# Layer 3's spread of the routing weights as one rounded matmul over 72 rows

## The chip, the cores and the metric

One core of one Trainium2 chip. The metric is device time in microseconds of one execution of the whole program; before the change the median of 3 runs is 439.09 us (438.92 to 439.54).

## The reference, cut to what matters

Four layers, each `x = x + ffn(cond(x))`, over `x` of 64 x 32 x 512. The change lies in the feed-forward part of the third layer (`L2` in the names of the inputs), and the spread that it rewrites is the einsum that makes `p_mix`:

```python
z = jnp.einsum('btd,dr->btr', x, A)                      # rank 32
logits = (1 - GAMMA) * H_slice / H_scale + GAMMA * delta_slice / d_scale
probs = jax.nn.softmax(logits, axis=-1)
topk_vals, _ = jax.lax.top_k(probs, TOP_K)
mask = jax.nn.sigmoid((probs - topk_vals[..., -1:]) / SOFT_TOPK_TEMP)
weights = probs * mask
weights = weights / (jnp.sum(weights, axis=-1, keepdims=True) + 1e-09)
weights_full = jnp.repeat(weights, N_GRAM, axis=1)
p_mix = jnp.einsum('bte,er->btr', weights_full, LiMEs)   # 8 weights to 32 ranks
delta = jnp.einsum('btr,ro->bto', z * p_mix, Bmat) * scaling
return H + delta
```

## The kernel before, in words

The 2048 rows of `x` are 16 tiles of 128 rows (NT), held in SBUF; four tiles make a group (G = 4, so NG = 4 groups). Every engine has a program of its own whose order is written out by hand, and the engines meet through counting semaphores; each engine takes its instructions in order. In the code layers are counted from 0, so the layer with the routing weights has number 2 there and the last one number 3.

Large matmuls keep fp32 precision by splitting. A value is rounded to fp32r (the `hi` part, made by ScalarE with a copy), the remainder is subtracted from it (the `lo` part, made by VectorE or POOL), and TensorE adds three one-pass products, `hi*hi`, `lo*hi` and `hi*lo` (`mm3`, lines 1138 to 1142).

The part around the change, for each group `i`:

- `turn_w` (line 1552, TensorE) transposes the weights of the group's four tiles into PSUM, 8 rows by 512 columns. For group 0 that is done after `apply_w2(2, 3)`'s first half, for groups 1 to 3 together after `apply_w2(3, 2)`.
- `mix_w_sb` (line 568, ScalarE) copies them to the tile `w2T` in SBUF, 8 x 512 a group.
- `mix_limes` (line 1557, TensorE) spreads them: one fp32 matmul of the table `LiMEs` (8 rows, three times 32 columns side by side, in `cst`) and `w2T` gives `p_mix` in PSUM, 96 rows by 512 columns, that is three copies of 32 ranks.
- `scale_z` (line 1081, VectorE) multiplies it with `z`, `zp_hi` (line 572, ScalarE) rounds the product, `zp_lo` (line 1087, VectorE) puts the remainder into the middle 32 rows.
- `deltas` (line 1561, TensorE) multiplies it with the split `Bmat`, 98 rows, four one-pass matmuls a group, and `add_delta` (line 1092, VectorE) adds the four results to `x`.

After the additions of a group comes `mix(3, i)` (line 1393, TensorE), the per-batch channel mix of the last layer: 128 small matmuls from `x`. Its result is given a bias (one of the four banks by VectorE at line 841, three by ScalarE at line 516), is transposed by VectorE (line 853), rounded by ScalarE (`mix_y_hi`, line 520) and split by VectorE (`mix_y_lo`, line 855). Then `apply_w3` (line 1597) multiplies it with the last layer's weight.

The order of each engine is this. ScalarE (lines 584 to 600): `w3_hi` twice, `mix_w_sb(0)`, `w3_hi` twice, `zp_hi(0)`, `mix_y(3, 0)`, `mix_w_sb(1)`, `mix_y_hi(3, 0)`, `mix_w_sb(2)`, `mix_w_sb(3)`, `zp_hi(1)`, and then groups 1 to 3. VectorE (lines 1097 to 1131): `w3_sum(2)`, `split_b`, `w3_sum(3)`, `scale_z(0)`, an `add_to_x`, `zp_lo(0)`, and so on; for group 1 `mix_y_lo(3, 0)`, `add_to_x(2, 3, 2)`, `add_to_x(2, 3, 3)`, `scale_z(1)`, `zp_lo(1)`. TensorE (lines 1568 to 1625): `turn_w(0)`, `merge_w3(3)`, `mix_limes(0)`, half of `apply_w2(2, 3)`, ..., `deltas(0)`, ..., `mix(3, 0)`, ..., `turn_w(1)` to `turn_w(3)`, `apply_w2(3, 3)`, `mix_limes(1)`, and then for each group `apply_w3` with `deltas(i + 1)`, `mix(3, i + 1)` and `mix_limes(i + 2)` between its phases.

POOL (lines 648 to 654) waits for the last convolution, sets two rows of the tile `ZP` to 1, and then waits for `bm_hi` to make the remainder of `Bmat` (`bm_lo`). ScalarE's convolution rounding and `slice_copy` (lines 544 to 556) and VectorE's `slices` (lines 951 to 960, first called at line 984) come earlier, in the third layer itself.

Of the kernel before, what the change touches and what calls it, by code (L numbers as in the profile page):

```python
# [31 lines left out]
P = 128  # L32
# [36 lines left out]
def build(nc, t_in, out, scratch, scratch_agg, scratch_bias):  # L69
    ctx = ExitStack()  # L70
    with ctx:
        def sb(name, shape, dt=F32):
            return ctx.enter_context(nc.sbuf_tensor(name, shape, dt))
# [16 lines left out]
        def over(name, shape, at, room_at, room, dt=F32):  # L90
            size = 4
            for n in shape[1:]:
                size *= n
            assert at + size <= room
            return nc.alloc_sbuf_tensor_at(name, shape, dt, offset=room_at + at)

        def over_wb(name, shape, at):

            return over(name, shape, at, WB_at, 4 * 4 * D * 4)

        def over_st(name, shape, at):

# [2 lines left out]
        def over_up(name, shape, at, dt=F32):  # L105
# [9 lines left out]
        raw_up = over_wb("raw_up", [P, 4, D], 24 * KB)  # L115

        z2 = over_wb("z2", [ZS, NT * P], 0)
        w2T = over_wb("w2T", [E2, NG, G * P], 8 * KB)
        zp = over_wb("zp", [ZS, NG, G * P], 16 * KB)
        w3_raw = over_wb("w3_raw", [P, 4, D], 24 * KB)  # L120

# [45 lines left out]
        kq0 = sb("kq0", [P, R, E0])  # L167
        KQ1 = sb("kq1", [P, R, 2 * E1], F32R)
        SL = sb("slice_w", [P, R, SLICES], F32R)
        bias3 = sb("bias3", [P, D])  # L170
        act_table = sb("act_table", [1, 1])
        att_nm = sb("att_nm", [B, 2])
# [35 lines left out]
            sct_ps sct_sb sc1_ps sc1_sb top_a took_a top_b took_b top_neg gate_exp gate_sum gate_ready  # L208
            z_ps zg_f zt_ps zt_hi zt_lo
            sl_zero sl_ps sl_sb sl_low z_low z2_sb z2_copies anc_ps anc_sb sl_top sl_diag max_ps max_all anc_eps anc_inv  # L210
            lg_step lg_exp lg_sig w_ready wT_ps wT_sb pm_ps zp_ready zp_hi zp_lo ones2_set bm_hi bm_lo bm_m bm_ready delta_ps delta_new
            e3_ready b3_ready w3_ps w3_f w3_hi w3_lo""".split()
        s = {n: sem(n) for n in NAMES}

# [11 lines left out]
        def mix_bank(i):  # L226

            return (1, 0, 1, 2)[i]
# [133 lines left out]
        def _(act):  # L362
# [113 lines left out]
            def conv_layer(layer, i):  # L476
                for r in range(R):
                    conv_y_hi(layer, i, r)


            def slice_copy(i):
                act.wait_ge(s["sl_ps"], i + 1)
                if i:

                    act.wait_ge(s["sl_sb"], i)
                copy(sl_lo[ZS:SLICES, 0:G * P // 2], pb[0][2 * Z2:2 * Z2 + 2 * E2, 1:G * P:2], ACT.Copy).then_inc(s["sl_low"], 1)
                if i:

                    act.wait_ge(s["z2_sb"], i)
                copy(sl_lo[0:Z2, :], pb[0][Z2:2 * Z2, :], ACT.Copy).then_inc(s["z_low"], 1)  # L490
# [51 lines left out]
                    mix_y_hi(1, i + 1)  # L542

            conv_layer(2, 0)
            slice_copy(0)
            conv_layer(2, 1)
            z2_copy(0)
# [19 lines left out]

            def mix_w_sb(i):
                act.wait_ge(s["wT_ps"], i + 1)
                copy(w2T[:, i], pb[mix_bank(i)][0:E2, :], ACT.Copy).then_inc(s["wT_sb"], 1)  # L570

            def zp_hi(i):
                if i:
# [29 lines left out]
        @block.gpsimd  # L603
        def _(pool):
            for j in range(CG):
                per_row = t_in["cst"][j * CO:(j + 1) * CO, C_FSIDE:C_FSIDE + 1].unsqueeze(0).broadcast_to((P // CO, CO, 1))
                pool.dma_start(fside[:, j:j + 1], per_row, allow_slow_non_contiguous=True).then_inc(s["fside_in"], 16)

            nc.gpsimd.memset(SL[:, :, 2 * Z2 + 2 * E2:ZS].bitcast(F32), 0.0).then_inc(s["sl_zero"], 1)

            def lo(dst, v, hi):

                return nc.gpsimd.tensor_tensor(dst, v, hi.bitcast(F32), ALU.subtract)  # L613

            def raw_lo(j, raw, c):
                pool.wait_ge(s["raw_hi"], 4 * j + c + 1)
                lo(WA[j][1][:, c], raw[:, c, :], WA[j][0][:, c]).then_inc(s["raw_lo"], 1)

            def h_lo(i):
                for c in range(4):  # L620
                    pool.wait_ge(s["h_hi"], 4 * i + (c + 1))
                    lo(ST[1][:, c], F[:, c], ST[0][:, c]).then_inc(s["h_lo"], 1)

            def stage_lo(w, i, slot, n):
                pool.wait_ge(s["stage_hi"], n)
                lo(w[1][:, bass.ds(i, 1), :].rearrange("p a n -> p (a n)"), stage[:, slot],
                   w[0][:, bass.ds(i, 1), :].rearrange("p a n -> p (a n)")).then_inc(s["stage_lo"], 1)


            for c in range(4):  # L630
                pool.wait_ge(s["raw_hi"], c + 1)
                lo(worg[1][:, c], raw_org[:, c, :], worg[0][:, c]).then_inc(s["org_lo"], 1)
            for c in range(4):
                raw_lo(1, raw_dn, c)
            for c in range(4):
                raw_lo(2, raw_up, c)
            h_lo(0)
            for j, w in enumerate((a1, b1)):
                stage_lo(w, 0, j, j + 1)
            with pool.Fori(1, NG) as i:  # L640
                h_lo(i)
                for j, w in enumerate((a1, b1)):
                    stage_lo(w, i, j, 2 * i + (j + 1))

            with pool.Fori(0, NG) as i:
                stage_lo(w2, i, 0, i + (2 * NG + 1))

            pool.wait_ge(s["y_ps"], 3 * NT)
            nc.gpsimd.memset(ZP[ZS:ZS + 2, :].bitcast(F32), 1.0).then_inc(s["ones2_set"], 1)

            pool.wait_ge(s["bm_hi"], 1)
            pool.wait_ge(s["ones2_set"], 1)
            lo(BM[2 * Z2:ZS, :], bmat[2 * Z2:ZS, :], BM[2 * Z2:ZS, :]).then_inc(s["bm_lo"], 1)
            pool.wait_ge(s["bm_lo"], 1)


            def add_bias(i):

                pool.wait_ge(s["y_ps"], upto(3, i, G - 1))
                for t in range(G):  # L660
                    nc.gpsimd.tensor_tensor(x_tile(i, t), x_tile(i, t), bias3[:, :], ALU.add).then_inc(s["bias3_added"], 1)  # L661

            for c in range(4):
                pool.wait_ge(s["w3_hi"], c + 1)
                lo(w3[1][:, c], w3_raw[:, c], w3[0][:, c]).then_inc(s["w3_lo"], 1)
            pool.wait_ge(s["b3_in"], 80)
            add_bias(0)
            with pool.Fori(1, NG) as i:
                add_bias(i)
# [3 lines left out]
        def _(dve):  # L673
# [268 lines left out]
            def split_b():  # L942


                ts(bmat_t[ZS:ZS + 2, :], BM[ZS:ZS + 2, :].bitcast(F32), cst[ZS:ZS + 2, C_LO:C_LO + 1], None, ALU.mult).then_inc(s["bm_m"], 1)
                dve.wait_ge(s["bm_m"], 1)
                stt(BM[ZS:ZS + 2, :], bmat[ZS:ZS + 2, :], cst[ZS:ZS + 2, C_LO + 1:C_LO + 2], bmat_t[ZS:ZS + 2, :], ALU.mult, ALU.add)\
                    .then_inc(s["bm_ready"], 1)


            def slices(i):

                def pairs(v):
                    return v.unsqueeze(2).broadcast_to((2 * E2, G * P // 2, 2))

                dve.wait_ge(s["sl_low"], i + 1)
                stt(sl_ring[ZS:SLICES, :].rearrange("p (j two) -> p j two", two=2), pairs(pb[0][ZS:SLICES, 1:G * P:2]),
                    cst[ZS:SLICES, C_SB:C_SB + 1], pairs(sl_lo[ZS:SLICES, 0:G * P // 2]), ALU.add, ALU.add).then_inc(s["sl_sb"], 1)
                dve.wait_ge(s["z_low"], i + 1)
                tt(z2[0:Z2, i * (G * P):(i + 1) * (G * P)], pb[0][0:Z2, :], sl_lo[0:Z2, :], ALU.add).then_inc(s["z2_sb"], 1)  # L960
# [17 lines left out]
            def conv2_turn(i):  # L978

                dve.wait_ge(s["y_hi"], upto(2, i - 1, R - 1))  # L980
                for j in range(CG):
                    conv_turn(2, i, j)

            slices(0)
            slice_max(0)
            anchors(0)
# [62 lines left out]
            def w3_sum(c):  # L1049

                dve.wait_ge(s["w3_ps"], c + 1)
                tt(w3_raw[:, c], pb[w3_bank(c)][:, :], w3_raw[:, c], ALU.add).then_inc(s["w3_f"], 1)
# [25 lines left out]
            then(nc.vector.reciprocal(lgs[:, 3], lgs[:, 2]))  # L1078
            tt(lg[:, 0], lg[:, 7], per_tile(lgs[:, 3]), ALU.mult).then_inc(s["w_ready"], 1)

            def scale_z(i):

                dve.wait_ge(s["pm_ps"], i + 1)
                dve.wait_ge(s["z2_copies"], 2 * i + 2)
                stt(zp[:, i], pb[limes_bank(i)][0:ZS, :], 0.5, z2[:, i * G * P:(i + 1) * G * P], ALU.mult, ALU.mult).then_inc(s["zp_ready"], 1)
# [11 lines left out]
            w3_sum(2)  # L1097
            dve.wait_ge(s["bm_hi"], 1)
            split_b()
            w3_sum(3)  # L1100
            scale_z(0)
            add_to_x(2, 2, 1)
# [7 lines left out]
            mix_turn(3, 0)  # L1110
            add_to_x(2, 3, 1)
            mix_y_lo(3, 0)
            add_to_x(2, 3, 2)
            add_to_x(2, 3, 3)
            scale_z(1)
# [19 lines left out]
        def _(pe):  # L1135
# [420 lines left out]

            def mix_limes(i):
                pe.wait_ge(s["wT_sb"], i + 1)
                mm(pb[limes_bank(i)][0:ZS, :], cst[0:E2, C_LIMES:C_LIMES + ZS], w2T[:, i, :], start=True, stop=True).then_inc(s["pm_ps"], 1)

            def deltas(i):

# [7 lines left out]
            turn_w(0)  # L1570
            pe.wait_ge(s["w3_f"], 1)
            merge_w3(3)
            mix_limes(0)
            apply_w2(2, 3, phases=range(2, 4))
            apply_w2(3, 0, phases=range(2))
# [158 lines left out]
```

## Time and profile before

| | |
|---|---|
| median of 3 runs | 439.09 us (438.92 to 439.54) |
| the profiled execution | 440.03 us |
| its span, first to last instruction | 438.2 us |
| TensorE busy | 425.9 us, 97% |
| VectorE busy | 258.9 us, 59% |
| ScalarE busy | 122.8 us, 28% |
| POOL busy | 80.8 us, 18% |
| mean granted clock of TensorE | 0.984 |

Times in the views are microseconds from the span's start. In a line of the timeline the first number is the start, the second the duration (of all instructions merged into the line), then come the engine, the line of the code, the operation, `output<-inputs`, the shapes, and the count; brackets give the idle time of the engine before it and what ended it. For a matmul the shape `8*96 8x512` means a stationary operand of 8 rows and 96 columns and a moving one of 8 rows and 512 columns. Ends of matmuls are modelled, so what they cost is read from start to start. PE is TensorE, DVE VectorE, ACT ScalarE. The granted clock is a share of the full 2.4 GHz.

### The profile page before, as it was taken

What the parts mean: (1) busy time and instruction counts of PE and PEld (TensorE: products, weight loads), DVE (VectorE), ACT (ScalarE), POOL (GpSimd) and SP (SyncE); (2) the same over time, 40 slices, a digit from 0 to 9 for tenths busy, and PEclk for the clock granted to TensorE, in tenths of its full rate; (3) what the DMA queues carried; (4) which work ended last, traced back from release to release, by engine and by line L of the source; (5) the groups of instructions that cost most, each with busy time, mean ns of one, the idle gap of its engine ahead of it and who ended that gap; (6) DMA issues with size and microseconds to landing.
All of it is one profiled execution on the core that took longest, in us unless ns stands there. A gap on an engine that the chain in (4) does not pass through costs nothing.

```text
span 438.2 us, 8998 instructions
## 1 busy us (share of the span) xinstructions
PE 425.9 (97%) x3640; PEld 318.5 (73%) x3640; DVE 258.9 (59%) x571; ACT 122.8 (28%) x293; POOL 80.8 (18%) x71
## 2 busy tenths in 40 slices
PE   8899999999999999999999999999999999999996
PEld 5574868868787887878878788765765658677685
DVE  3830556129026413486566765765869887777772
ACT  2444121122032014124223332311404433353240
POOL 2442530150042024010000100100000143143140
PEclk9896899999999999999999999999999999999999
DMA  8992340004001001001202014138630000011222
GB/s 272 346 368 68 84 126 21 0 15 131 0 0 49 0 0 26 1 1 60 62 17 84 22 52 129 41 100 311 137 97 2 1 0 2 1 73 49 89 82 96
DMA packets 31700, 33.06 MB, mean 75 GB/s; under 512 B 5798, under 2 KB 22566, under 8 KB 31144
## 3 DMA queue, kind: packets, MB, share of 16 engines
q1 hardware_dynamic: 31248, 31.98, 23.5%
q8 instruction: 27, 0.44, 0.4%
q10 hardware_dynamic: 288, 0.57, 0.4%
q14 instruction: 9, 0.07, 0.1%
q0 software_dynamic: 128, 0.00, 0.0%
HBM read 23.63 MB, written 8.91 MB: 74 GB/s over the span
## 4 chain that ended last, share of the span: by engine, by line
PE 80%; DVE 13%; ACT 2%; issue 2%; DMA 2%; SPq 1%; DVEq 0%; ACTq 0%
PE bank L1140 21%; PE bank L1142 19%; PE bank L1141 19%; PE bank L1151 5%; PE bank L1399 3%; DMA xf<-in_x 2%; PE bank L1419 2%; PE bank L1541 2%; ACT F L516 1%; PE bank L1353 1%; DVE y_lo L859 1%; DVE y_all L699 1%; DVE gate L899 1%; DVE x L718 1%; DVE F L692 1%
## 5 line engine op out<-in xcount | busy, mean ns | idle before, releaser
L1140 PE MATMUL bank<-wa_hi,y_hi 128*128 128x512 f32 x192 | 78.7, 410 | 0.0
L1142 PE MATMUL bank<-wa_hi,y_lo 128*128 128x512 f32 x192 | 75.5, 393 | 0.0
L1141 PE MATMUL bank<-wa_lo,y_hi 128*128 128x512 f32 x192 | 75.4, 393 | 0.0
L1140 PEld LDWEIGHTS bank<-wa_hi,y_hi 128*128 128x128 f32 x192 | 36.4, 190 | 15.5 <-issue 5.1
L1142 PEld LDWEIGHTS bank<-wa_hi,y_lo 128*128 128x128 f32 x192 | 36.3, 189 | 7.9
L1141 PEld LDWEIGHTS bank<-wa_lo,y_hi 128*128 128x128 f32 x192 | 36.4, 190 | 7.1 <-issue 0.2
L613 POOL TENSOR_TENSOR st_lo<-F,st_hi 128x512 fp32r<-128x512 f32 x16 | 20.6, 1291 | 94.4 <-ACT st_hi L406 94.4
L718 DVE TENSOR_TENSOR x<-bank,x 128x512 f32<-128x512 f32 (+1 forms) x48 | 32.0, 677 | 9.7 <-PE bank L1142 9.6
L734 DVE TENSOR_TENSOR F<-bank,coef 128x512 f32<-128x512 f32 x16 | 11.1, 691 | 38.1 <-PE bank L1142 38.1
L692 DVE TENSOR_TENSOR F<-bank,ctx_b 128x512 f32<-128x512 f32 x28 | 17.4, 683 | 26.6 <-PE bank L1151 26.6
L516 ACT ACTIVATE F<-bank,bias_t 128x128 f32<-128x128 f32 x80 | 21.5, 393 | 41.2 <-PE bank L1399 38.5
L375 ACT ACTIVATE y_hi<-y_all 128x512 fp32r<-128x512 f32 x28 | 15.3, 619 | 56.7 <-DVE y_all L699 56.7
L661 POOL TENSOR_TENSOR x<-x,bias 128x512 f32 (+1 forms) x16 | 20.2, 1292 | 40.1 <-PE bank L1399 40.1
L1140 PE MATMUL bank<-y_hi,wa_hi 128*128 128x512 f32 x64 | 26.7, 417 | 0.0
L1140 PE MATMUL bank<-wb_hi,st_hi 128*128 128x512 f32 x64 | 26.1, 408 | 0.0
L1141 PE MATMUL bank<-y_lo,wa_hi 128*128 128x512 f32 x64 | 26.0, 407 | 0.0
L1142 PE MATMUL bank<-y_hi,wa_lo 128*128 128x512 f32 x64 | 25.9, 404 | 0.0
L1140 PE MATMUL bank<-wb_hi,y_hi 128*128 128x512 f32 x64 | 25.6, 400 | 0.0
L1140 PE MATMUL bank<-wa_hi,st_hi 128*128 128x512 f32 x64 | 25.4, 397 | 0.0
L1142 PE MATMUL bank<-wb_hi,st_lo 128*128 128x512 f32 x64 | 25.1, 392 | 0.0
L1142 PE MATMUL bank<-wb_hi,y_lo 128*128 128x512 f32 x64 | 25.0, 391 | 0.0
L1141 PE MATMUL bank<-wb_lo,st_hi 128*128 128x512 f32 x64 | 25.0, 391 | 0.0
(196 smaller groups left out, 751.7 us busy)
## 6 DMA issues: line engine op xcount, KB each, us to landing
xf<-in_x SPq DMA_DIRECT2D x16, 256.0 KB, 5.3
x<-in_x SPq DMA_DIRECT2D x4, 1024.0 KB, 17.2
scratch_x<-x SPq DMA_DIRECT2D x16, 256.0 KB, 2.2
xf<-scratch_x SPq DMA_DIRECT2D x16, 256.0 KB, 3.9
out_x<-x SPq DMA_DIRECT2D x16, 256.0 KB, 2.0
x<-in_worg SPq DMA_DIRECT2D x1, 1024.0 KB, 7.5
raw_dn<-in_lora_dn SPq DMA_DIRECT2D x1, 1024.0 KB, 11.4
raw_up<-in_lora_up SPq DMA_DIRECT2D x1, 1024.0 KB, 13.9
```

The lines of the kernel that those rows point to most:

```text
L375: copy(y_hi[:, r, :], y_all[:, r, :], ACT.Copy).then_inc(s["y_hi"], 1)
L516: last = copy(F[:, b, t * P:(t + 1) * P], pb[b][:, t * P:(t + 1) * P], ACT.Identity, bias=bias_t[:, layer // 2, batch:batch + 1])
L613: return nc.gpsimd.tensor_tensor(dst, v, hi.bitcast(F32), ALU.subtract)
L661: nc.gpsimd.tensor_tensor(x_tile(i, t), x_tile(i, t), bias3[:, :], ALU.add).then_inc(s["bias3_added"], 1)
L692: tt(F[:, j].rearrange("p (n m) -> p n m", n=GB), pb[j][:, :].rearrange("p (n m) -> p n m", n=GB), ctx_b[:, layer // 2, j, bass.ds(i * GB, ...
L718: tt(xt, pb[4 + t][:, :], xt, ALU.add).then_inc(s["x_new"], 1)
L734: tt(F[:, c].rearrange("p (b o) -> p b o", b=GB), pb[(c + 2) % 4][:, :].rearrange("p (b o) -> p b o", b=GB), coef[:, c, :].unsqueeze(2).br ...
L1140: mm(out, lh, rh, start=first, stop=False, skip_group_check=True)
L1141: mm(out, lh, rl, start=False, stop=False, skip_group_check=True)
L1142: return mm(out, ll, rh, start=False, stop=last, skip_group_check=True)
L1151: last = mm(pb[j][32 * q:32 * q + 32, :].rearrange("p (t b m) -> p t b m", t=G, b=TB), w[rows, d, :], xf[rows, :, :, d + 32 * q:d + 32 * q ...
L1399: last = mm(pb[b][32 * q:32 * q + 32, t * P:(t + 1) * P].rearrange("p (r m) -> p r m", r=R), agg[rows, i * G + t, :], x[rows, i * G + t, : ...
```

## The change

The spread's fp32 matmul over 8 rows becomes one fp32r matmul over 72 rows. The new stationary tile `limes_r` has the rounded table in rows 0 to 7 and 32 to 39 and the table's remainder in rows 64 to 71; the moving tile `w2T` becomes 72 rows high, with the rounded weights in rows 0 to 7 and 64 to 71 and their remainder in rows 32 to 39. All other rows are 0. So one pass sums high times high, high times low and low times high.

ScalarE copies (and rounds) the table twice, after `conv_layer(2, 0)`, and in `mix_w_sb` copies the weights twice instead of once. VectorE subtracts the table's remainder ahead of `slices(0)`, and a new `w2T_lo(i)` makes the remainder of the weights: for group 0 between `split_b` and `w3_sum(3)`, for groups 1 to 3 together after `mix_y_lo(3, 0)`. POOL sets both tiles to 0, `limes_r` at the start and `w2T` ahead of `bm_lo`. `mix_limes(i)` now waits, through `wT_sb`, for VectorE's `w2T_lo(i)` instead of for ScalarE's copy.

```diff
--- before.py
+++ after.py
@@ -94,9 +94,9 @@
             assert at + size <= room
             return nc.alloc_sbuf_tensor_at(name, shape, dt, offset=room_at + at)
 
-        def over_wb(name, shape, at):
-
-            return over(name, shape, at, WB_at, 4 * 4 * D * 4)
+        def over_wb(name, shape, at, dt=F32):
+
+            return over(name, shape, at, WB_at, 4 * 4 * D * 4, dt)
 
         def over_st(name, shape, at):
 
@@ -115,7 +115,8 @@
         raw_up = over_wb("raw_up", [P, 4, D], 24 * KB)
 
         z2 = over_wb("z2", [ZS, NT * P], 0)
-        w2T = over_wb("w2T", [E2, NG, G * P], 8 * KB)
+        LS = 64 + E2
+        w2T = over_wb("w2T", [LS, NG, G * P], 8 * KB, F32R)
         zp = over_wb("zp", [ZS, NG, G * P], 16 * KB)
         w3_raw = over_wb("w3_raw", [P, 4, D], 24 * KB)
 
@@ -167,6 +168,7 @@
         kq0 = sb("kq0", [P, R, E0])
         KQ1 = sb("kq1", [P, R, 2 * E1], F32R)
         SL = sb("slice_w", [P, R, SLICES], F32R)
+        limes = sb("limes_r", [LS, ZS], F32R)
         bias3 = sb("bias3", [P, D])
         act_table = sb("act_table", [1, 1])
         att_nm = sb("att_nm", [B, 2])
@@ -208,7 +210,7 @@
             sct_ps sct_sb sc1_ps sc1_sb top_a took_a top_b took_b top_neg gate_exp gate_sum gate_ready
             z_ps zg_f zt_ps zt_hi zt_lo
             sl_zero sl_ps sl_sb sl_low z_low z2_sb z2_copies anc_ps anc_sb sl_top sl_diag max_ps max_all anc_eps anc_inv
-            lg_step lg_exp lg_sig w_ready wT_ps wT_sb pm_ps zp_ready zp_hi zp_lo ones2_set bm_hi bm_lo bm_m bm_ready delta_ps delta_new
+            lg_step lg_exp lg_sig w_ready wT_ps wT_hi wT_sb w2T_zero limes_zero limes_hi limes_lo pm_ps zp_ready zp_hi zp_lo ones2_set bm_hi bm_lo bm_m bm_ready delta_ps delta_new
             e3_ready b3_ready w3_ps w3_f w3_hi w3_lo""".split()
         s = {n: sem(n) for n in NAMES}
 
@@ -542,6 +544,9 @@
                     mix_y_hi(1, i + 1)
 
             conv_layer(2, 0)
+            act.wait_ge(s["limes_zero"], 1)
+            for k in range(2):
+                copy(limes[32 * k:32 * k + E2, :], cst[0:E2, C_LIMES:C_LIMES + ZS], ACT.Copy).then_inc(s["limes_hi"], 1)
             slice_copy(0)
             conv_layer(2, 1)
             z2_copy(0)
@@ -567,7 +572,10 @@
 
             def mix_w_sb(i):
                 act.wait_ge(s["wT_ps"], i + 1)
-                copy(w2T[:, i], pb[mix_bank(i)][0:E2, :], ACT.Copy).then_inc(s["wT_sb"], 1)
+                if i == 0:
+                    act.wait_ge(s["w2T_zero"], 1)
+                copy(w2T[0:E2, i], pb[mix_bank(i)][0:E2, :], ACT.Copy).then_inc(s["wT_hi"], 1)
+                copy(w2T[64:LS, i], pb[mix_bank(i)][0:E2, :], ACT.Copy).then_inc(s["wT_hi"], 1)
 
             def zp_hi(i):
                 if i:
@@ -608,6 +616,7 @@
 
             nc.gpsimd.memset(SL[:, :, 2 * Z2 + 2 * E2:ZS].bitcast(F32), 0.0).then_inc(s["sl_zero"], 1)
 
+            nc.gpsimd.memset(limes[:, :].bitcast(F32), 0.0).then_inc(s["limes_zero"], 1)
             def lo(dst, v, hi):
 
                 return nc.gpsimd.tensor_tensor(dst, v, hi.bitcast(F32), ALU.subtract)
@@ -647,6 +656,8 @@
 
             pool.wait_ge(s["y_ps"], 3 * NT)
             nc.gpsimd.memset(ZP[ZS:ZS + 2, :].bitcast(F32), 1.0).then_inc(s["ones2_set"], 1)
+            nc.gpsimd.memset(w2T[:, :, :].bitcast(F32), 0.0).then_inc(s["w2T_zero"], 1)
+            pool.wait_ge(s["w2T_zero"], 1)
 
             pool.wait_ge(s["bm_hi"], 1)
             pool.wait_ge(s["ones2_set"], 1)
@@ -981,6 +992,8 @@
                 for j in range(CG):
                     conv_turn(2, i, j)
 
+            dve.wait_ge(s["limes_hi"], 2)
+            tt(limes[64:LS, :], cst[0:E2, C_LIMES:C_LIMES + ZS], limes[0:E2, :].bitcast(F32), ALU.subtract).then_inc(s["limes_lo"], 1)
             slices(0)
             slice_max(0)
             anchors(0)
@@ -1078,6 +1091,11 @@
             then(nc.vector.reciprocal(lgs[:, 3], lgs[:, 2]))
             tt(lg[:, 0], lg[:, 7], per_tile(lgs[:, 3]), ALU.mult).then_inc(s["w_ready"], 1)
 
+            def w2T_lo(i):
+
+                dve.wait_ge(s["wT_hi"], 2 * i + 2)
+                tt(w2T[32:32 + E2, i], pb[mix_bank(i)][0:E2, :], w2T[0:E2, i].bitcast(F32), ALU.subtract).then_inc(s["wT_sb"], 1)
+
             def scale_z(i):
 
                 dve.wait_ge(s["pm_ps"], i + 1)
@@ -1097,6 +1115,7 @@
             w3_sum(2)
             dve.wait_ge(s["bm_hi"], 1)
             split_b()
+            w2T_lo(0)
             w3_sum(3)
             scale_z(0)
             add_to_x(2, 2, 1)
@@ -1110,6 +1129,8 @@
             mix_turn(3, 0)
             add_to_x(2, 3, 1)
             mix_y_lo(3, 0)
+            for i in range(1, NG):
+                w2T_lo(i)
             add_to_x(2, 3, 2)
             add_to_x(2, 3, 3)
             scale_z(1)
@@ -1556,7 +1577,7 @@
 
             def mix_limes(i):
                 pe.wait_ge(s["wT_sb"], i + 1)
-                mm(pb[limes_bank(i)][0:ZS, :], cst[0:E2, C_LIMES:C_LIMES + ZS], w2T[:, i, :], start=True, stop=True).then_inc(s["pm_ps"], 1)
+                mm(pb[limes_bank(i)][0:ZS, :], limes[:, :], w2T[:, i, :], start=True, stop=True).then_inc(s["pm_ps"], 1)
 
             def deltas(i):
 
@@ -1570,6 +1591,7 @@
             turn_w(0)
             pe.wait_ge(s["w3_f"], 1)
             merge_w3(3)
+            pe.wait_ge(s["limes_lo"], 1)
             mix_limes(0)
             apply_w2(2, 3, phases=range(2, 4))
             apply_w2(3, 0, phases=range(2))
```

## Rows read from the trace of the kernel before

**Rows 1.** The page: busy time, share of the span, instructions, by engine.

```profile
PE 425.9 (97%) x3640; PEld 318.5 (73%) x3640; DVE 258.9 (59%) x571; ACT 122.8 (28%) x293; POOL 80.8 (18%) x71
```

**Rows 2.** The chain that ended last, in order of time: start, us, what.

```profile
377.15 1.02 PE bank L1559 x2
...
394.85 0.69 DVE zp_r L1090
395.68 1.15 PE bank L1566 x4
```

**Rows 3.** Waits of TensorE, 376 to 412: us in total, times, longest.

```profile
PE bank L1566 <- DVE zp_r L1090: 0.4, 2, 0.2
```

**Rows 4.** Timeline of TensorE, 345 to 412.

```profile
359.21 1.09 PE L1559 MATMUL bank<-w2T,cst 8*96 8x512 f32 x2
...
376.76 0.39 PE L1142 MATMUL bank<-wa_hi,y_lo 128*128 128x512 f32 x1
377.08 1.09 PE L1559 MATMUL bank<-w2T,cst 8*96 8x512 f32 x2
...
378.44 0.40 PE L1141 MATMUL bank<-wa_lo,y_hi 128*128 128x512 f32 x1
...
380.96 1.09 PE L1566 MATMUL bank<-bmat_r,zp_r 98*128 98x512 f32 x4
...
383.93 1.91 PE L1399 MATMUL bank<-x,agg 32*32 32x128 f32 x128 [0.50 <-DVE x L1095]
```

**Rows 5.** Timeline of POOL, 327 to 412.

```profile
332.85 0.52 POOL L649 MEMSET zp_r<- 2x512 f32 x1 [56.22 <-PE bank L1151]
345.07 1.26 POOL L613 TENSOR_TENSOR bmat_r<-bmat,bmat_r 32x512 fp32r<-32x512 f32 x1 [11.70 <-ACT bmat_r L560]
```

**Rows 6.** Timeline of all engines, 298.6 to 299.3, at the first slices.

```profile
298.71 0.38 ACT L486 ACTIVATE sl_lo<-bank 16x256 f32<-16x256 f32 x1 [1.83 <-PE bank L1485]
...
299.13 0.76 DVE L957 SCALAR_TENSOR_TENSOR sl_ring<-bank,cst,sl_lo 16x512 f32<-16x512 f32 x1 [0.68 <-ACT sl_lo L486]
```

**Rows 7.** Timeline of ScalarE, 327 to 412.

```profile
329.96 1.28 ACT L497 ACTIVATE z<-z 32x512 f32<-32x512 f32 x2
...
357.60 0.59 ACT L570 ACTIVATE w2T<-bank 8x512 f32<-8x512 f32 x1 [3.54 <-PE bank L1554]
358.09 0.61 ACT L582 ACTIVATE wa_hi<-w_raw 128x512 fp32r<-128x512 f32 x1
...
373.54 0.59 ACT L570 ACTIVATE w2T<-bank 8x512 f32<-8x512 f32 x1 [1.59 <-PE bank L1554]
374.04 2.18 ACT L523 ACTIVATE y_hi<-y_all 128x512 fp32r<-128x512 f32 x4
```

**Rows 8.** Timeline of VectorE, 327 to 412.

```profile
358.06 0.75 DVE L947 SCALAR_TENSOR_TENSOR bmat_r<-bmat,cst,bmat_t 2x512 fp32r<-2x512 f32 x1
...
361.73 0.86 DVE L1090 TENSOR_TENSOR zp_r<-zp,zp_r 32x512 fp32r<-32x512 f32 x1
...
374.68 2.50 DVE L859 TENSOR_TENSOR y_lo<-y_all,y_hi 128x512 fp32r<-128x512 f32 x4 [1.40 <-ACT y_hi L523]
377.10 1.28 DVE L718 TENSOR_TENSOR x<-bank,x 128x512 f32<-128x512 f32 x2
...
379.73 0.68 DVE L1090 TENSOR_TENSOR zp_r<-zp,zp_r 32x512 fp32r<-32x512 f32 x1 [0.76 <-ACT zp_r L577]
...
395.56 0.69 DVE L718 TENSOR_TENSOR x<-bank,x 128x512 f32<-128x512 f32 x1
```

**Rows 9.** Timeline of TensorE, 10 to 21.

```profile
14.27 1.69 PE L1164 MATMUL bank<-xf,conv 32*32 32x256 f32 x54 [1.38 <-issue]
```

**Rows 10.** A stretch: us, busy (count) of PE, PEld, DVE, ACT, POOL; clock, DMA share, GB/s.

```profile
15.00:19.00 4.00, 4.00 (x30) 2.71 (x29) 4.00 (x9) 0.00 (x0) 1.72 (x2) 0.57 1.03 418
```

## The prediction

> **What bounds the kernel now.** I read the page's busy shares first, and there TensorE looks like the bound of everything: 97% of the span [rows 1]. That is an average over stages, so the next view is the chain of waits in order of time, in the stretch in which the four spreads (L1559) run. It says something else. The spread of group 1 stands on the chain with its full 1.02 us at 377.15, inside a run of matmuls that no wait breaks. But before the deltas of group 2 (395.68) the chain runs over VectorE's remainder of zp (L1090) and not over TensorE [rows 2]. TensorE's own waits confirm it: it stood still before L1566 twice, 0.4 us in all, released by L1090 [rows 3]; these are the deltas of groups 2 and 3. So up to about 381 TensorE sets the pace, and from mix(3, 1) on each round is set by mix, bias, transpose, rounding, remainder, scaling and rounding of zp, on ScalarE and VectorE. The question is therefore what the new ScalarE and VectorE work does before the deltas of group 1, where TensorE now has little in hand over that chain.
>
> **What TensorE saves.** The fp32 spread is two passes. From the matmul before it (376.76) to the second matmul behind it (378.44) are 1.68 us [rows 4]. The 11 one-pass matmuls from 378.44 to 380.96 take 0.23 us each, so three one-pass matmuls would take 0.69: a saving of 0.99 us a group, 3.96 for four. That 72 rows go at the same 0.23 I take from the four 98-row deltas: 1.09 us with a modelled 0.39 for the last, 0.23 apart [rows 4].
>
> **What is added with cover.** Two memsets on POOL. That of limes_r lies at the start. That of w2T follows one of 2x512 which took 0.52 us, so four times the columns are at most 2.1 us; POOL then stood idle 11.70 us until bm_hi [rows 5], and w2T is first wanted at 357. Cost nothing; without that cover, up to 2.1 us on the wait for bm_lo. The two ScalarE copies of the LiMEs table lie ahead of slice_copy(0), in an idle of 1.83 us before 298.71, and a 16x256 copy there took 0.38: the pair is at most 0.76. VectorE's subtraction lies in 0.68 us of idle before 299.13 [rows 6] and has 96 columns, against 0.68 us for 512: nothing, at worst 0.1.
>
> **Group 0.** ScalarE's first copy runs 357.60 to 358.19 and the second, behind it, to about 358.78; the next w3_hi moves by 0.6, which only delays the POOL remainders that are wanted at 378. VectorE is in split_b until 358.81 [rows 7, 8], so the subtraction runs from 358.84 to 359.52 (0.68, as zp's remainder took [rows 8]). TensorE starts 0.14 us after VectorE's end (394.85 plus 0.69, to 395.68 [rows 2]), at 359.66 instead of 359.21 [rows 4]: a new stall of 0.45. Then two matmuls at 0.23 and some 0.06 for the restart bring the second matmul behind it to 360.2, where it stood 1.36 after 359.21, at 360.57. Gain **0.37**, not 0.99; bounds 0 and 0.99. VectorE's scale_z comes some 0.2 earlier too, so the deltas of group 0 do not wait.
>
> **Group 1.** Everything begins 0.37 earlier. On ScalarE the copy w2T(1) stands ahead of the rounding of y: 373.54, then y_hi at 374.04, so 0.50 for the copy [rows 7]. Now there are two, the second writing from row 64. Does the second overlap the first? Two copies to rows 32 and 64 took 1.28 us together, 0.64 each, no overlap, where copies that stay at row 0 start 0.49 apart (357.60, 358.09) [rows 7]. I take the first, as the nearer: 2 times 0.59 plus two gaps of 0.01 instead of 0.50, so y_hi is **0.69** later, and with it VectorE's remainder of y (L859), which waited for it. The Trainium skill (ScalarE: Activation LUTs, What ACT_TABLE_LOAD costs) states that back-to-back ACTIVATEs overlap by about 93 ns; by that the sum below would be 0.19 less, an estimate from the page. The row with moving output rows is against it.
>
> On VectorE the order is now: four remainders of y, w2T_lo(1), (2), (3), add_to_x twice, scale_z(1), zp_lo(1). From the first remainder to add_to_x were 2.42 us (374.68 to 377.10) [rows 8]. After: 2.50 for the four, and w2T_lo starts only at their end, since its output begins at row 32 (zp_lo at 394.85, whose output does so too, was followed 0.71 later at 395.56, where instructions on the same rows follow in 0.60 [rows 2, 8]). Then 0.60 each for (1) and (2), some 0.12 of waiting in front of (3), because ScalarE's four copies at 0.59 now end that late behind y_hi, and 0.68 plus two gaps of 0.03: 4.56 in all, so **2.14** added. Per subtraction the bounds are 0.60 and 0.89, from the pitch and from the longest zp_lo, 0.86 [rows 8].
>
> **Slack.** zp_lo(1) ended at 380.41 (379.73 plus 0.68 [rows 8]); with 0.14 the deltas could have started at 380.55, and TensorE came at 380.96 [rows 4]: **0.41** in hand. TensorE itself now waits twice: before the spread of group 1 for w2T_lo(1), some 1.5 us, and before the deltas, some 1.8.
>
> **Sum.** Minus 0.37, plus 0.69, plus 2.14, minus 0.41: the deltas of group 1 start **2.05 us later**. The additions behind them already kept mix(3, 1) waiting 0.50 [rows 4], so the mix moves by all of it. Groups 2 and 3: the saved 0.99 us each turns into more waiting before the deltas, as L1090 ends that wait already [rows 3]; nothing gained, and nothing added there, since all of w2T is made in group 1. From the last mix on nothing is changed. The profiled execution took 440.03 us around a span of 438.2, and 0.94 more than the median of the runs, 439.09. On the execution 442.08; on the median **441.1**.
>
> **Rivals.** *TensorE's time counts (faster).* If ScalarE and VectorE had room for the new work before the deltas of group 1, group 0 would pay 0.99 and group 1 its slack of 0.41: 1.4 less, 437.7; were all four spreads to pay, 3.96 less, 435.1. For it: 97% busy. Against it: the waits before L1566 and VectorE's place on the chain. It decides from where the work added ahead of zp_lo(1) costs less than 0.78 (0.37 plus 0.41); I count 2.83. Chance 0.07.
>
> *Cheap small instructions (no change).* If 8 rows were much cheaper than 128, with 0.2 a subtraction and no gaps, 0.6 and 0.5 against 0.78 leave plus 0.3: 439.4. Against it: an 8-row copy takes 0.59, nearly the 0.61 of 128 rows [rows 7]. Chance 0.11.
>
> *The clock falls.* Early in the run TensorE idled 1.38 us before 14.27, and from 15 to 19 the granted clock averaged 0.57, so it was mostly at 1.2 GHz: 1.7 us lost of four [rows 9, 10]. My two new idles are as long, though dense matmuls stand around them where small-tile ones stood there. A fall behind the second would hit mix(3, 1): 1.0 to 1.7 more, 442.1 to 442.8. The Trainium skill (TensorE: Matmul & The Clock Gate, A second HAM failure mode) tells of a kernel whose short idles between groups of matmuls let the clock swing; in this stretch no row here shows it. Chance 0.11.
>
> *Still two passes.* If the rounded matmul ran as two passes, group 0 would lose 0.45 instead of gaining 0.37, and the rest stays: 441.9. Chance 0.03.
>
> **How the numbers follow.** The forecast has 0.68. A measurement of this kernel can tell about 0.2%, 0.88 us, from no change. Slower: 0.68, 0.11 and 0.03 make 0.82; same 0.11; faster 0.07. The forecast's own bounds: low, the gain of group 0 at 0.99, the copies overlapped (0.19 less) and no gaps on VectorE (0.2 less) give plus 1.0, 440.1; high, 0.89 a subtraction (0.6 more) and no gain in group 0 give plus 3.0, 442.1. Towards the no-change case I go down to 439.4, towards the clock up to 442.5.
>
> **What would show it.** Right: L1559 four times, one pass, of 0.39; TensorE waiting before it in groups 0 and 1 for VectorE's new subtraction; the deltas of group 1 near 383.0, released by L1090, and those of groups 2 and 3 with some 1.2 us of waiting; ScalarE's y_hi behind two unoverlapped copies. Wrong: the deltas of group 1 without a wait, subtractions far below 0.6, or a granted clock under 1.00 between 378 and 390.

## The result, and the profile after

The changed kernel takes 441.33 us (median of 19 runs, 439.52 to 442.49), the kernel before beside it 438.42 (19 runs, 436.53 to 441.1). The ratio is 1.006, with a 95% interval of 1.0043 to 1.0076: slower by some 2.6 us (1.9 to 3.3); the two medians themselves are 2.91 apart. The forecast was 441.1 within 439.4 to 442.5, slower by 2.05.

The page of the changed kernel gives the engines' busy time and the granted clock in 40 slices. TensorE has 4.0 us less work than before [rows 1], VectorE 3.3 us more, ScalarE 3.0 more, POOL 1.9 more, and the span is longer.

```profile
span 440.2 us, 9005 instructions
...
PE 421.9 (96%) x3636; PEld 317.5 (72%) x3636; DVE 262.2 (60%) x576; ACT 125.8 (29%) x299; POOL 82.7 (19%) x73
...
PEclk9995999999999999999999999999999999999999
```

The profiled executions reach the same place at different times (`turn_w(0)` at 356.96 before, at 356.30 after, between 354.0 and 357.0 over all kernels here), because the granted clock falls a varying number of times early in the run: over the first 60 us it averaged 0.89 before and 0.91 after, and from 60 to 357 it was 1.00 in both. So stages are compared from the start of `turn_w(0)`, the last step ahead of the changed spread; of the new work only POOL's memsets and the table's copies and subtraction lie before it. The timeline of TensorE in the kernel before has that start, and the deltas of groups 0 and 3:

```profile
356.96 0.60 PE L1554 MATMUL bank<-cst,lg 128*8 128x128 f32 x4
...
363.10 1.09 PE L1566 MATMUL bank<-bmat_r,zp_r 98*128 98x512 f32 x4
...
411.25 1.15 PE L1566 MATMUL bank<-bmat_r,zp_r 98*128 98x512 f32 x4 [0.21 <-DVE zp_r L1090]
```

The same view of the changed kernel, with the spread (now L1580), the deltas (L1587) and the mix (L1420) of each group:

```profile
356.30 0.60 PE L1575 MATMUL bank<-cst,lg 128*8 128x128 f32 x4
...
359.01 0.44 PE L1580 MATMUL bank<-w2T,limes_r 72*96 72x512 f32 x1 [0.39 <-DVE w2T L1097]
362.32 1.17 PE L1587 MATMUL bank<-bmat_r,zp_r 98*128 98x512 f32 x4
...
372.23 1.47 PE L1575 MATMUL bank<-cst,lg 128*8 128x128 f32 x12
...
378.01 0.48 PE L1580 MATMUL bank<-w2T,limes_r 72*96 72x512 f32 x1 [1.54 <-DVE w2T L1097]
382.79 1.17 PE L1587 MATMUL bank<-bmat_r,zp_r 98*128 98x512 f32 x4 [1.56 <-DVE zp_r L1108]
385.84 1.90 PE L1420 MATMUL bank<-x,agg 32*32 32x128 f32 x128 [0.49 <-DVE x L1113]
...
397.64 1.17 PE L1587 MATMUL bank<-bmat_r,zp_r 98*128 98x512 f32 x4 [1.26 <-DVE zp_r L1108]
...
413.23 1.17 PE L1587 MATMUL bank<-bmat_r,zp_r 98*128 98x512 f32 x4 [1.22 <-DVE zp_r L1108]
```

The spread of group 0 is one instruction of 0.44 where [rows 4] have two in 1.09. What that saved, and more, has become waiting: TensorE's waits, taken over the stretch from 350 to the end (us in total, times, longest), are 6.4 us; before they were 0.9, that is 0.4 [rows 3] and the 0.5 ahead of the mix [rows 4].

```profile
PE bank L1587 <- DVE zp_r L1108: 4.0, 3, 1.6
PE bank L1580 <- DVE w2T L1097: 1.9, 2, 1.5
PE bank L1420 <- DVE x L1113: 0.5, 1, 0.5
```

From `turn_w(0)` to the deltas of group 1 it takes 26.49 us instead of 24.00. That is 2.49 of the 2.66 by which the whole rest of the kernel grew (81.24 to 83.90). Behind it the rounds nearly hold their length: from the deltas of group 1 to those of group 2 are 14.85 us, and 14.72 before (380.96 [rows 4] to 395.68 [rows 2]); from there to those of group 3 are 15.59, and 15.57 before (to 411.25). Why the deltas of group 1 are late stands in ScalarE's timeline:

```profile
372.86 0.59 ACT L577 ACTIVATE w2T<-bank 8x512 fp32r<-8x512 f32 x1 [1.59 <-PE bank L1575]
373.47 0.59 ACT L578 ACTIVATE w2T<-bank 8x512 fp32r<-8x512 f32 x1
374.08 2.19 ACT L525 ACTIVATE y_hi<-y_all 128x512 fp32r<-128x512 f32 x4
...
378.00 0.59 ACT L578 ACTIVATE w2T<-bank 8x512 fp32r<-8x512 f32 x1
```

and in VectorE's:

```profile
374.75 2.50 DVE L870 TENSOR_TENSOR y_lo<-y_all,y_hi 128x512 fp32r<-128x512 f32 x4 [2.15 <-ACT y_hi L525]
377.28 2.02 DVE L1097 TENSOR_TENSOR w2T<-bank,w2T 8x512 fp32r<-8x512 f32 x3
379.33 1.29 DVE L729 TENSOR_TENSOR x<-bank,x 128x512 f32<-128x512 f32 x2
...
381.97 0.68 DVE L1108 TENSOR_TENSOR zp_r<-zp,zp_r 32x512 fp32r<-32x512 f32 x1 [0.76 <-ACT zp_r L585]
```

The two copies do not overlap (0.61 apart), so y_hi starts 1.22 behind the first one instead of 0.50 [rows 7]. From the first remainder of y to the additions are 4.58 us instead of 2.42 [rows 8], the three new subtractions with their gaps.

### The profile page after: what moved, and what is told of

It is laid out like the page before. It is cut to its first block, busy times and chain, and to the rows that moved or that the text cites. A ratio compares the mean times of both kernels' runs of the same rounds, so it can differ in the third digit from the quotient of the medians.

```text
span 440.2 us, 9005 instructions
## 1 busy us (share of the span) xinstructions
PE 421.9 (96%) x3636; PEld 317.5 (72%) x3636; DVE 262.2 (60%) x576; ACT 125.8 (29%) x299; POOL 82.7 (19%) x73
## 4 chain that ended last, share of the span: by engine, by line
PE 75%; DVE 16%; ACT 4%; issue 2%; DMA 2%; SPq 1%; DVEq 0%; ACTq 0%
PE bank L1161 20%; PE bank L1163 18%; PE bank L1162 18%; PE bank L1172 5%; PE bank L1420 3%; DMA xf<-in_x 2%; PE bank L1440 2%; ACT F L518 1%; DVE x L729 1%; PE bank L1374 1%; DVE y_lo L870 1%; DVE y_all L710 1%; DVE gate L910 1%; DVE F L703 1%; PE bank L1587 1%
## 5 line engine op out<-in xcount | busy, mean ns | idle before, releaser
L1162 PE MATMUL bank<-wb_lo,y_hi 128*128 128x512 f32 x64 | 25.0, 391 | 0.0
```

What stands on the lines that cost most here:

```text
L1162: mm(out, lh, rl, start=False, stop=False, skip_group_check=True)
```

## The experiments

All were compared with the kernel before on the same chip. Single runs of the kernel before lie between 435.67 and 439.62 us beside the first experiments, so ratios stand beside the stretch from `turn_w(0)` to the end of the span in the profiled execution, called the rest (81.24 before, 83.90 with the change). Each rest is that of one execution. The diffs are shown in part; the words beside them say what else they hold.

**Without the subtractions of groups 1 to 3.**

```diff
-            for i in range(1, NG):
-                w2T_lo(i)
```

`mix_limes(i)` and the deltas wait for the copies instead.

> Groups 1 to 3 leave out the remainder of the weights (rows 32 to 39 of w2T stay 0 there), so VectorE has no new instruction behind mix_y_lo(3, 0). Theory (the new ScalarE and VectorE work ahead of the deltas of group 1 is the cost): the 2.14 us on VectorE go, the 0.70 of ScalarE's copies stay against 0.41 of slack. From turn_w(0) to the first deltas of group 1 about 24.3 us (24.00 before, 26.49 with the change); total 0.3 to 0.5 us slower than before. Rival (the cost lies in the 72-row matmul, its restarts or the clock): about 2.6 us slower, as with the change.

Ratio 1.0022 (1.0004 to 1.004); the rest takes 81.73, 0.49 more than before. `turn_w(0)` was at 355.87, and the deltas of group 1 are 24.32 behind it:

```profile
375.87 0.40 PE L1581 MATMUL bank<-w2T,limes_r 72*96 72x512 f32 x1
380.19 1.16 PE L1588 MATMUL bank<-bmat_r,zp_r 98*128 98x512 f32 x4 [1.18 <-DVE zp_r L1108]
```

Three instructions of VectorE are 2.17 of the 2.66 us. The matmul of 72 rows stays in this kernel and runs without a wait ahead of it.

**Without the second copies of groups 1 to 3.**

```diff
-                copy(w2T[64:LS, i], pb[mix_bank(i)][0:E2, :], ACT.Copy).then_inc(s["wT_hi"], 1)
+                if i == 0:
+                    copy(w2T[64:LS, i], pb[mix_bank(i)][0:E2, :], ACT.Copy).then_inc(s["wT_hi"], 1)
```

`w2T_lo(i)` waits for the one copy that is left.

> Groups 1 to 3 leave out the second copy of the weights (rows 64 to 71 of w2T stay 0 there). Theory: the rounding of y starts 0.5 us behind the first copy instead of 1.2, and the third subtraction no longer waits for ScalarE: 0.70 plus 0.12 less, so from turn_w(0) to the deltas of group 1 25.7 us, and 1.8 us slower than before. If ScalarE's two copies did overlap, or if they were hidden: under 0.3 us less than the change, 2.4 or more slower than before.

Ratio 1.0034 (1.001 to 1.0058); the rest takes 83.01, 1.77 more than before, with the deltas of group 1 at 25.57. In its ScalarE timeline the copies, which now all write from row 0, overlap again with what follows:

```profile
371.72 0.59 ACT L577 ACTIVATE w2T<-bank 8x512 fp32r<-8x512 f32 x1 [1.59 <-PE bank L1576]
372.21 2.18 ACT L525 ACTIVATE y_hi<-y_all 128x512 fp32r<-128x512 f32 x4
374.30 1.05 ACT L577 ACTIVATE w2T<-bank 8x512 fp32r<-8x512 f32 x2
```

So the second copy costs 0.9, of which 0.7 is its time ahead of y_hi. The prediction took two copies with moving output rows not to overlap, and that was right. The Trainium skill (ScalarE: Activation LUTs, What ACT_TABLE_LOAD costs) states that back-to-back ACTIVATEs overlap by about 93 ns. The trace of this kernel agrees (0.10: a copy of 0.59 with y_hi 0.49 behind its start), that of the changed kernel does not for its two copies (0.61 apart).

**POOL's last remainder of w3 behind VectorE's zp_lo(0).** In the changed kernel the deltas of group 0 start 6.02 behind `turn_w(0)`; 5.77 were forecast. zp_lo(0) there lasted 1.29 us instead of 0.68. The timelines of POOL and VectorE in the changed kernel:

```profile
360.33 1.30 POOL L622 TENSOR_TENSOR wa_lo<-w_raw,wa_hi 128x512 fp32r<-128x512 f32 x1 [0.17 <-ACT wa_hi L590]
```

```profile
360.88 1.29 DVE L1108 TENSOR_TENSOR zp_r<-zp,zp_r 32x512 fp32r<-32x512 f32 x1
```

It ends 0.54 us behind POOL's instruction. In the kernel before, the long one of [rows 8] does too: POOL's ran from 360.75 to 362.05, zp_lo to 362.59.

```diff
                 pool.wait_ge(s["w3_hi"], c + 1)
+                if c == 3:
+                    pool.wait_ge(s["zp_lo"], 1)
```

> Nothing left out; POOL's last remainder of w3 waits for zp_lo(0) of VectorE. Theory for what ate the gain of group 0: the two instructions, both with two operands in SBUF, can't run at once, and zp_lo(0) stretched to 1.29 us behind POOL's. Then zp_lo(0) takes 0.68, starts POOL's 1.3 us behind it, and the deltas of group 0 come 5.75 us behind turn_w(0) (6.02 with the change, 6.14 before); total 0.25 to 0.4 us less than the change, 2.2 to 2.4 slower than before. Rival (zp_lo was late for another reason): 1.29 stays, and no change against the changed kernel.

In this kernel's timelines of VectorE and POOL the two stand one behind the other:

```profile
358.63 0.68 DVE L1110 TENSOR_TENSOR zp_r<-zp,zp_r 32x512 fp32r<-32x512 f32 x1
```

```profile
359.45 1.30 POOL L622 TENSOR_TENSOR wa_lo<-w_raw,wa_hi 128x512 fp32r<-128x512 f32 x1 [1.54 <-DVE zp_r L1110]
```

and TensorE's has, with `turn_w(0)` at 354.06:

```profile
359.81 1.09 PE L1589 MATMUL bank<-bmat_r,zp_r 98*128 98x512 f32 x4
```

The deltas of group 0 come at 5.75 and the rest takes 83.54, 0.36 less than the change. The ratio of the medians, 1.0079 (1.005 to 1.0109), can't show so little. The Trainium skill (SBUF — State Buffer, SBUF: two separate sides) states that a VectorE instruction with two SBUF inputs and a GpSimd one that reads SBUF share a port pair by an exclusive lock, and that the loser blocks fully. These rows agree: with POOL's running, VectorE's ended 0.54 behind it, twice, and took 0.68 without it.

**The rounded matmul alone, in the kernel before.** Eight rows, both remainders left out in all groups.

```diff
-                mm(pb[limes_bank(i)][0:ZS, :], cst[0:E2, C_LIMES:C_LIMES + ZS], w2T[:, i, :], start=True, stop=True).then_inc(s["pm_ps"], 1)
+                mm(pb[limes_bank(i)][0:ZS, :], limes[:, :], w2T[:, i, :], start=True, stop=True).then_inc(s["pm_ps"], 1)
```

> The kernel before with the rounded one-pass matmul over 8 rows alone; both remainders are left out in all groups, with no added copy or subtraction but one small rounded copy of the table. Theory (TensorE has 0.4 us in hand over the chain before the deltas of groups 0 and 1, and nothing in groups 2 and 3): 0.6 to 0.8 us faster than before, with waits of about 1.2 us before the deltas of groups 2 and 3. Rival (TensorE's time counts everywhere): 3.96 us faster.

Ratio 1.0004 (0.9983 to 1.0025), no difference by the medians; the rest takes 80.73, 0.51 less than before and just under what was expected. Of TensorE's waits over the stretch from 350, the one before the deltas:

```profile
PE bank L1568 <- DVE zp_r L1092: 1.7, 2, 0.9
```

The rest of the answer lies in TensorE's timeline of this kernel around the spread of group 1,

```profile
376.08 0.39 PE L1144 MATMUL bank<-wa_hi,y_lo 128*128 128x512 f32 x1
376.40 0.47 PE L1561 MATMUL bank<-w2T,limes_r 8*96 8x512 f32 x1
...
377.14 0.39 PE L1143 MATMUL bank<-wa_lo,y_hi 128*128 128x512 f32 x1
```

and of the changed kernel around that of group 2, where it doesn't wait either:

```profile
391.66 0.39 PE L1163 MATMUL bank<-wa_hi,y_lo 128*128 128x512 f32 x1
391.89 0.40 PE L1580 MATMUL bank<-w2T,limes_r 72*96 72x512 f32 x1
...
392.36 0.40 PE L1162 MATMUL bank<-wa_lo,y_hi 128*128 128x512 f32 x1
```

From the matmul before to the second behind are 1.06 us with 8 rows, 0.70 with 72, and 1.68 with fp32 [rows 4]. So the 8-row matmul still breaks the stream, and this kernel saves 0.62 a group, 2.5 us in all, and not 3.96. Of these 2.5, half a microsecond reaches the end, with nothing added to pay for it: in groups 2 and 3 the wait for zp_lo grows from 0.2 to 0.86 and 0.83 and takes all of the saved time. That settles the rival that TensorE's time counts: a gain of 2.5 would be a ratio of 0.994, outside the interval. With 72 rows a group saves 0.98; 0.99 was forecast.

**Rounding y ahead of the copies.**

```diff
-            mix_w_sb(1)
             mix_y_hi(3, 0)
+            mix_w_sb(1)
```

> Nothing left out; ScalarE rounds y of group 0 ahead of the copies of the weights instead of behind the first two. Theory: y is rounded 2.0 us earlier, TensorE no longer waits before the spread of group 1, and then ScalarE's six copies at 0.6 us set VectorE's third subtraction, so the deltas of group 1 come only 0.8 us earlier than with the change: 25.7 us behind turn_w(0), and from turn_w(0) to the end 83.1 (83.90 with the change, 81.24 before). Were the copies no limit: 24.5 and 81.9.

The deltas of group 1 came at 25.66, as expected, but the rest took 84.06, not 83.1 (ratio 1.0079, 1.0053 to 1.0105). Here TensorE no longer stops before the spread, so all its waiting ahead of the deltas of group 1 falls into one idle of 2.34 us:

```profile
381.20 1.17 PE L1587 MATMUL bank<-bmat_r,zp_r 98*128 98x512 f32 x4 [2.34 <-DVE zp_r L1108]
```

The granted clock in stretches around it (us, busy time and count of PE, PEld, DVE, ACT and POOL; clock, DMA share, GB/s):

```profile
380.00:382.00 2.00, 0.80 (x4) 0.70 (x5) 0.97 (x2) 0.34 (x1) 0.00 (x0) 1.00 0.00 0
382.00:383.00 1.00, 1.00 (x4) 0.80 (x3) 1.00 (x3) 0.00 (x0) 0.00 (x0) 0.60 0.07 16
383.00:384.00 1.00, 1.00 (x4) 0.78 (x3) 1.00 (x3) 0.00 (x0) 0.00 (x0) 0.50 0.00 0
384.00:385.00 1.00, 1.00 (x19) 0.35 (x33) 0.80 (x2) 0.00 (x0) 0.00 (x0) 0.50 0.00 0
385.00:386.00 1.00, 1.00 (x69) 0.88 (x66) 0.00 (x0) 0.00 (x0) 0.00 (x0) 0.69 0.12 45
```

The clock fell to its lower level, 1.2 GHz, for some three microseconds, and from the deltas to the end of the mix there were 5.75 us (381.20 to 386.95) instead of 4.88 in the changed kernel (382.79 to 387.67). These 0.87 are most of the 0.96 by which the rest missed. In the changed kernel, with two idles of 1.54 and 1.56, it stayed up:

```profile
378.00:382.00 4.00, 3.22 (x13) 2.36 (x13) 3.15 (x6) 1.21 (x2) 0.00 (x0) 1.00 0.00 0
382.00:384.00 2.00, 1.21 (x5) 1.05 (x6) 1.35 (x3) 0.00 (x0) 0.00 (x0) 1.00 0.04 8
```

**The new work moved off the chain.** y is rounded first; the second copies are made last, from SBUF; scale_z(1) and zp_lo(1) go between the subtractions; two additions go behind the deltas; POOL waits as above. VectorE's part of the diff for group 1:

```diff
-            for i in range(1, NG):
-                w2T_lo(i)
-            add_to_x(2, 3, 2)
-            add_to_x(2, 3, 3)
-            scale_z(1)
-            zp_lo(1)
+            w2T_lo(1)
+            w2T_lo(2)
+            scale_z(1)
+            w2T_lo(3)
+            zp_lo(1)
```

> Nothing left out. The change with its new work moved off the chain: y rounded first, the second copies taken from SBUF and made last, scale_z(1) and zp_lo(1) between and ahead of what can wait, two additions behind the deltas, POOL's last remainder behind zp_lo(0). Theory: the deltas of group 1 are bound by TensorE at 22.8 us behind turn_w(0), mix(3, 1) at 25.8 by VectorE's additions, groups 2 and 3 are bound by their chain as before; turn_w(0) to the end 80.0 (81.24 before), 1.2 us faster than before. Rival (the rounded spread costs time of itself): slower than before.

Ratio 0.9988 (0.9972 to 1.0005); the rest takes 80.61, 0.63 less than before and half of what was expected; the medians can't tell that from no change. The deltas of group 1 at 23.15 were bound by TensorE, but TensorE had waited 0.37 before the spread, because the remainders of y, now earlier, met POOL's additions of the bias, which ran to 370.98, and took 3.35 instead of 2.50. The timelines of POOL and VectorE in this kernel:

```profile
365.94 5.04 POOL L677 TENSOR_TENSOR x<-x,bias 128x512 f32<-128x512 f32 x4 [5.26 <-PE bank L1429]
```

```profile
369.98 3.35 DVE L877 TENSOR_TENSOR y_lo<-y_all,y_hi 128x512 fp32r<-128x512 f32 x4
```

**The chain of groups 2 and 3 shortened too,** with the rounded spread, and, in a second kernel, with the fp32 spread. On TensorE `mix_limes(i + 2)` goes ahead of `apply_w3(i, 2)`; VectorE's part is this:

```diff
                 mix_turn(3, i)
+                if i < NG - 1:
+                    scale_z(i + 1)
                 add_to_x(3, i - 1, 1)
-                add_to_x(3, i - 1, 2)
+                if i == NG - 1:
+                    add_to_x(3, i - 1, 2)
                 mix_y_lo(3, i)
                 if i < NG - 1:
-                    scale_z(i + 1)
                     zp_lo(i + 1)
+                    add_to_x(3, i - 1, 2)
                 add_to_x(3, i - 1, 3)
```

> The same, and in groups 2 and 3 the spread runs one matmul block earlier, scale_z ahead of the remainder of y and zp_lo directly behind it. Theory: the deltas of groups 2 and 3 then wait for TensorE alone, so the two saved passes pay there as well: 1.5 us a group, turn_w(0) to the end 77.1, 4.2 us faster than before. Rival (the chain ends the wait all the same): 80.0.

> The kernel before, with its fp32 spread, in the same new order. Theory: TensorE is the bound in all four groups here too, so what separates this kernel from the one with the rounded spread is 0.99 us for each spread that counts: 80.0 from turn_w(0) to the end, 2.9 more than with the rounded spread. Rival (the new order alone did it, and the rounded spread is worth nothing): 77 for both.

With the rounded spread: ratio 0.9915 (0.989 to 0.994), 434.71 us beside 438.44, the rest 77.89, where 77.1 was expected; 0.61 of this miss was there in the kernel above already. With the fp32 spread in the same order: ratio 0.9986 (0.9969 to 1.0002), 437.72 us, the rest 80.35. TensorE's timeline of the first of the two shows no wait before the deltas of groups 2 and 3 any more:

```profile
392.69 1.16 PE L1600 MATMUL bank<-bmat_r,zp_r 98*128 98x512 f32 x4
...
406.96 1.16 PE L1600 MATMUL bank<-bmat_r,zp_r 98*128 98x512 f32 x4
```

They are not quite free of VectorE, though: those of group 2 start 0.15 behind the end of zp_lo(2), and four take 1.16 as they do after a wait. So there the chain and TensorE are about level. VectorE's timeline has

```profile
391.86 0.68 DVE L1115 TENSOR_TENSOR zp_r<-zp,zp_r 32x512 fp32r<-32x512 f32 x1
```

and TensorE's of the second kernel, where nothing delays the deltas, has

```profile
394.87 1.09 PE L1572 MATMUL bank<-bmat_r,zp_r 98*128 98x512 f32 x4
...
410.00 1.09 PE L1572 MATMUL bank<-bmat_r,zp_r 98*128 98x512 f32 x4
```

Counted from `turn_w(0)` (356.11 and 356.55), the deltas of groups 0 to 3 come 0.44, 0.84, 1.74 and 2.60 us earlier with the rounded spread, so groups 2 and 3 now gain 0.90 and 0.86 each where the change gained nothing. The two kernels are 2.46 us of the rest apart; 2.9 were expected. So in this order the rounded spread pays, and the first kernel beats both the kernel before and the changed one. The new order alone, with the fp32 spread, gives 0.89 of the rest; the medians can't tell that from no change.

## Why the prediction was right, step by step

The forecast named the place, the deltas of group 1, and its terms hold but for one. That its 441.1 comes within 0.23 of the measured 441.33 is luck in part: it started from 439.09, the median of 3 runs, and the 19 runs of the kernel before give 438.42. The rest, which is free of that, grew by 2.66.

- *ScalarE's second copy:* 0.69 forecast, 0.72 in the trace. Taking it out gave 0.89 together with VectorE's wait for the last copy, forecast at 0.81.
- *VectorE's subtractions:* 2.14 forecast, 2.16 in the trace, 2.17 by taking them out.
- *Group 0:* here the step failed. The stall before the spread was sized well (0.46; 0.45 forecast), but of the gain of 0.37 there was 0.02 left at `turn_w(1)` (15.93 us behind `turn_w(0)`, 15.95 before). The prediction said that VectorE's scale_z comes earlier and so the deltas do not wait. scale_z did come earlier; zp_lo behind it could not, since it ends 0.54 us behind POOL's last remainder of w3, which now starts 4.03 us behind `turn_w(0)` instead of 3.79. The prediction had the later w3_hi down as a delay that only meets remainders wanted at 378. But VectorE's new subtraction puts w3_sum(3) back by 0.24, with it ScalarE's last w3_hi (3.32 behind `turn_w(0)` instead of 3.08) and POOL's remainder, and so keeps it in the way of zp_lo(0). The prediction used the 0.86 of [rows 8] as a mere upper bound for a duration; it was the same collision. It cost 0.25 of the 0.35, and 0.08 to 0.10 went on the restart of TensorE, whose four deltas take 1.17 after a wait instead of 1.09.
- *Slack:* 0.41 forecast. With the trace's own terms, minus 0.02, plus 0.72, plus 2.16, minus 0.41, the deltas of group 1 come 2.45 later; 2.49 was measured.
- *Groups 2 and 3:* nothing gained, as forecast; the waits before the deltas are 1.26 and 1.22 instead of 0.20 and 0.21. Behind the deltas of group 1 another 0.17 are lost, 0.08 of them where the deltas restart TensorE (mix(3, 1) starts 3.05 behind them instead of 2.97); the other 0.09 was not followed up.
- *POOL's memsets and the table's copies:* without cost, as forecast. The memset of w2T took 1.81 us, and the next instruction of POOL had 9.91 of idle before it. From the convolution ahead of the table's copies (L1151 at 286.50 before, L1172 at 285.76 after) to `turn_w(0)` are 70.54 us instead of 70.46.

Of the rivals, the one in which TensorE's time counts fell with the matmul alone. That of two passes fell with the single matmul of 0.44. Cheap small instructions fell with 2.02 for three subtractions of 8 rows. The fall of the clock did not come behind the two idles in the profiled execution of the changed kernel, but behind the longer idle of the kernel that rounds first it came, and cost some 0.9 us.

From the forecast 2.05 to the 2.66 of the rest are thus 0.35 of lost gain in group 0, 0.05 more on ScalarE and VectorE, 0.17 behind the deltas of group 1, and 0.04 that no term accounts for.

## What to carry to other kernels

A busy share of 97% did not tell what a saved matmul would pay: look, for each place, which wait ends last before TensorE's next step, and how much TensorE has in hand there. Work that was moved from TensorE to engines on that chain cost its full time once the slack of 0.41 was used, 8 rows or not; the same spread paid 2.46 us in an order that took the new work off the chain. A duration that is longer than its fellows in a trace (here 0.86 beside 0.68) wants an explanation before it is used as an upper bound; here it was a collision.

## What the runs showed of the hardware that was not expected

A subtraction on VectorE with two SBUF operands ended 0.54 us behind a POOL subtraction that was running, both before and after the change, and four of 128 rows took 2.98 us (y rounded first) and 3.35 (new work moved) instead of 2.50 where they began beside POOL's additions. ScalarE's copies of 0.59 us overlapped by 0.1 with the next instruction when it wrote from the same first row (0.49 apart), and not at all when the first row changed between 0 and 64 (0.61 apart). After one idle of 2.34 us between dense matmuls the granted clock fell to 1.2 GHz for some three microseconds; after two idles of about 1.55, with 13 matmuls between them, it did not. A one-pass matmul over 8 rows among dense ones cost 0.36 us more than one over 72 rows (1.06 against 0.70 for it and its neighbours).
